# Two attention units share one row maximum; GpSimd folds their row sum and multiplies the factors

## The chip, the core and the metric

The kernel runs as one program on one core of a Trainium2 chip. Five engines work in parallel, each on its own list of instructions: TensorE (PE: matrix products; PEld: its weight loads), VectorE (DVE), ScalarE (ACT), GpSimd (POOL), and SyncE (SP), which starts most DMAs. They wait for each other by semaphores that an instruction raises when it is done. The metric is the time of one execution on the device, in microseconds (us): the median of three runs of the kernel before is 1157.66 us (1156.83 to 1158.05).

## The reference

Input x has 4 images of 64 channels, 56 x 56 pixels. Four layers follow each other: a convolution of which the partial sums over 16 products are clipped, rounded, summed and wrapped to 8 bits; self-attention over the 3136 pixels of an image; a depthwise and a pointwise convolution with batch norms and cuts of weak channels; and a mixture of 8 experts of which 2 are taken for each image. Only the attention matters here:

```
q = einsum('dc,bcn->bdn', wq, xf) + bq      # 8 x 3136 per image
k = einsum('dc,bcn->bdn', wk, xf) + bk
v = einsum('oc,bcn->bon', wv, xf) + bv      # 64 x 3136
energy = einsum('bdi,bdj->bij', q, k)       # 3136 x 3136
attn = softmax(energy, axis=-1)
out = einsum('bij,bci->bcj', attn, v)
x = gamma * out + x
```

The softmax runs over j for a fixed i, and the product with v sums over i. So v, which belongs to i, can carry the row's denominator: it is scaled by it ahead of the product.

## The kernel before, in words

For each image b there is an attention stage and then an "image round", in which the convolutions of the next image and the layers behind this image's attention are worked off. The attention of an image is cut into 25 tiles t of 128 rows i (64 in the last), and each row of 3136 keys j into 7 units u of 448 keys. All lists are written out by hand; nothing is scheduled.

For a unit, TensorE makes the scores in one of four PSUM banks of `work` (`e_step`, L873; banks are taken in turn, so the scores of unit u+4 wait for the exponential of unit u). VectorE takes the row maximum of the 448 scores, negated (`row_max`, L1206), and ScalarE writes exp(score - maximum) to `probs` and sums the row at the same time (L673; in the trace this is an ACTIVATE with an ACTIVATION_READ_ACCUMULATOR behind it). Every unit has a maximum and a row sum of its own.

Behind the seven units VectorE takes the best maximum of the row (`row_top`, L1212), and ScalarE makes seven factors exp(maximum of the unit - best maximum) (L678). In the next tile, behind the maximum of its unit 2, VectorE works off `row_total` for the tile before: the sum of row sums times factors (L1218, two instructions in the trace: the sum and the read of its accumulator), the reciprocal (L1221) and the factors times the reciprocal, `v_factor` (L1223). GpSimd waits for `v_factor` and multiplies the tile's v with each unit's factor, in two instructions for units 0 to 3 and 4 to 6 (`scale_v`, L620; its output lies in the buffer `rounded`). TensorE then multiplies `v_scaled` with `probs` (`o_step`, L884); in its list the first quarter of these products of tile t stands behind the scores of tile t+1, the other three between the scores of tile t+2. `probs` has two buffers, taken in turn by the tiles. At an image's end `row_total`, `scale_v` and the last products follow each other without other work between, and then the image round begins.

Of the kernel before, what the change touches and what calls it, by code (L numbers as in the profile page):

```python
# [14 lines left out]
ALU = mybir.AluOpType  # L15
# [9 lines left out]
P = 128  # L25
# [43 lines left out]
EXPS = NE * NT  # L69
PAIRS = NSUB * NT  # L70
# [104 lines left out]
def build(nc, t_in, out):  # L175
# [6 lines left out]
    with ExitStack() as ctx:  # L182
# [3 lines left out]
        def sem(name):  # L186
# [68 lines left out]
        neg_max = sb("neg_max", [P, 2, NE])  # L255
        neg_top = sb("neg_top", [P, 2, 1])
        row_sum = sb("row_sum", [P, 2, NE])
        factor = sb("factor", [P, 2, NE])
        weighed = sb("weighed", [P, NE])
        denom = sb("denom", [P, 1])  # L260
        inv_denom = sb("inv_denom", [P, 1])
        v_factor = sb("v_factor", [P, 2, NE])

        v_scaled = rounded[:].rearrange("p a h n -> p (a h n)").bitcast(F32)[:, 4 * CH:4 * CH + 2 * NE * C].rearrange(
            "p (a u o) -> p a u o", a=2, u=NE)
# [44 lines left out]
        den_done, inv_done, vf_done, v_ready, o_mm = (  # L310
            sem("den_done"), sem("inv_done"), sem("vf_done"), sem("v_ready"), sem("o_mm"))
# [97 lines left out]
        def energy_bank(place, u):  # L409

            return (NE * place + u) % WBANKS

# [139 lines left out]
        def _(pool):  # L552
# [55 lines left out]

            def scale_v(b, t, odd, rows=P):

                n = b * NT + t
                pool.wait_ge(vf_done, n + 1)
                if t == 0:
                    pool.wait_ge(v_done, NSUB * (b + 1))
                if t >= 2:
                    pool.wait_ge(o_mm, n * NSUB - NSUB)
# [21 lines left out]
        def _(act):  # L638
# [28 lines left out]
            def tile(b, t, rows=P):  # L667
                n, odd = b * NT + t, t % 2
                for u in range(NE):
                    act.wait_ge(max_done, n * NE + u + 1)  # L670
                    if t >= 2:
                        act.wait_ge(o_mm, n * NSUB + u // 2 + 1 - 2 * NSUB)
                    act.activation(probs[0:rows, odd, u], work[0:rows, energy_bank(t % TURN, u), 0:KEYS], ACT.Exp,  # L673
                                   bias=neg_max[0:rows, odd, u:u + 1],
                                   accum_out=row_sum[0:rows, odd, u:u + 1]).then_inc(exp_done, 1)
# [82 lines left out]
        def _(pe):  # L758
# [118 lines left out]
            def o_step(b, t, s):  # L877
# [4 lines left out]
                for h in range(2):  # L882
                    u, n, at = (2 * s + h, KEYS, 0) if s < WHOLE else (NE - 1, REST, REST * h)
                    mm = pe.matmul(acc[C * h:C * h + C, s, 0:n], v_scaled[0:rows, odd, u, :], probs[0:rows, odd, u, at:at + n],  # L884
                                   start=(t == 0), stop=(t == NT - 1))
# [154 lines left out]
        def _(dve):  # L1040
# [162 lines left out]
            def row_max(b, t, u, rows):  # L1203

                dve.wait_ge(e_mm, b * EXPS + t * NE + u + 1)
                dve.tensor_reduce(neg_max[0:rows, t % 2, u:u + 1], work[0:rows, energy_bank(t % TURN, u), 0:KEYS], AX.X,  # L1206
                                  ALU.max, negate=True).then_inc(max_done, 1)

            def row_top(b, t, rows):
                k, odd = b * NT + t, t % 2  # L1210
                dve.wait_ge(max_done, k * NE + NE)
                dve.tensor_reduce(neg_top[0:rows, odd], neg_max[0:rows, odd], AX.X, ALU.min).then_inc(top_done, 1)  # L1212

            def row_total(b, t, rows):

                k, odd = b * NT + t, t % 2
                dve.wait_ge(factor_done, k + 1)
                dve.tensor_tensor_reduce(weighed[0:rows], row_sum[0:rows, odd], factor[0:rows, odd], 1.0, 0.0,  # L1218
                                         ALU.mult, ALU.add, denom[0:rows]).then_inc(den_done, 1)
                dve.wait_ge(den_done, k + 1)  # L1220
                dve.reciprocal(inv_denom[0:rows], denom[0:rows]).then_inc(inv_done, 1)  # L1221
                dve.wait_ge(inv_done, k + 1)
# [209 lines left out]
            for b in range(B):  # L1432
                for t in range(NT):
                    tile(b, t, P if t < NT - 1 else LASTROWS)
                row_total(b, NT - 1, LASTROWS)
                residual(b)
# [21 lines left out]
```

## Time and profile before

| | |
|---|---|
| median of 3 runs | 1157.66 us |
| the profiled execution | 1161.72 us, span of its instructions 1160.0 us |
| busy, share of the span | PE 86%, DVE 69%, ACT 70%, POOL 17% |
| attention of the four images | some 120 us each, from about 156, 388, 648 and 908 us |
| mean granted clock of TensorE | 0.945 |

The profile lists every instruction with its start, its length and the idle time of its engine before it. Instructions of one engine overlap a little: the next may start before the one in front has ended, so that the step from start to start is shorter than the length. An instruction that waits for a result of its own engine starts only behind that one's end. The shares are means over stages that are limited by different engines.

### The profile page before, as it was taken

The page shows a single profiled execution, that of the slowest core. Times are in us where ns is not written, and L with a number is a line of the kernel's source. Part 1 is how long each engine was busy: PE and PEld are TensorE (multiplying, and loading weights), DVE is VectorE, ACT ScalarE, POOL GpSimd, SP SyncE. Part 2 cuts the span into 40 slices and gives each one's busy share as a digit, 9 for nine tenths or more (in the row PEclk, how much of TensorE's full clock was granted, in tenths as well). Part 3 has the DMA queues.
Part 4 walks back from the last instruction along what each step waited for, and adds up shares of the span by engine and source line. Part 5 has one row for each costly group of instructions (what it writes and reads, how often), then busy time and mean ns, then how long its engine had stood idle before and what let it go on. Part 6 is the DMA issues. An engine that isn't in the chain of part 4 may idle for free.

```text
span 1160.0 us, 20367 instructions
## 1 busy us (share of the span) xinstructions
PE 1000.2 (86%) x7112; PEld 444.5 (38%) x7112; DVE 800.9 (69%) x1976; ACT 815.6 (70%) x1971; POOL 197.9 (17%) x277
## 2 busy tenths in 40 slices
PE   0677679998776799998888899998888899999998
PEld 0345323333333333345444333345444333344443
DVE  7466569998766699988544699958444699974200
ACT  0564669996776699976765799976765799942311
POOL 0032112225111122250011222210011222210000
PEclk9998879997988699999999899999999899999999
DMA  7993870001539910012420593012420500001400
GB/s 239 293 284 86 318 213 1 2 1 51 140 103 267 334 31 1 2 51 81 121 72 8 123 385 84 2 50 82 121 72 8 122 2 1 1 2 44 100 8 21
DMA packets 86949, 113.96 MB, mean 98 GB/s; under 512 B 7919, under 2 KB 72703, under 8 KB 86847
## 3 DMA queue, kind: packets, MB, share of 16 engines
q1 hardware_dynamic: 84464, 109.79, 33.1%
q10 hardware_dynamic: 2382, 2.88, 0.8%
q8 instruction: 56, 0.92, 0.3%
q14 instruction: 47, 0.38, 0.1%
HBM read 51.10 MB, written 48.11 MB: 86 GB/s over the span
## 4 chain that ended last, share of the span: by engine, by line
PE 31%; ACT 22%; issue 9%; DVE 4%; POOL 0%; DVEq 0%; ACTq 0%; POOLq 0%
ACT probs L673 17%; PE acc L968 16%; PE work L818 3%; PE acc L884 3%; PE work L843 2%; PE acc L984 2%; PE work L873 2%; PE acc L830 1%; ACT rounded L650 1%; ACT factor L678 1%; DVE rounded L1190 1%; PE work L952 1%; PE work L930 1%; DVE probs L1239 1%; ACT probs L657 1%
## 5 line engine op out<-in xcount | busy, mean ns | idle before, releaser
L673 ACT ACTIVATE probs<-work,neg_max 128x448 f32<-128x448 f32 (+1 forms) x700 | 433.5, 643 | 13.2 <-DVE neg_max L1206 13.2
L1206 DVE TENSOR_REDUCE neg_max<-work 128x1 f32<-128x448 f32 (+1 forms) x700 | 392.8, 615 | 13.2 <-PE work L873 13.1
L884 PE MATMUL acc<-probs,rounded 128*64 128x448 f32 (+3 forms) x1600 | 334.6, 500 | 2.4 <-POOL rounded L620 2.1
L650 ACT ACTIVATE rounded<-work 128x784 int16<-128x784 f32 x264 | 210.4, 821 | 114.8 <-PE work L818 109.9
L873 PE MATMUL work<-k,q 96*64 96x448 bf16 x1372 | 249.2, 383 | 25.2 <-POOL k L606 9.8
L1190 DVE TENSOR_SCALAR rounded<-rounded 128x784 bf16<-128x784 int16 x288 | 140.6, 497 | 127.1 <-ACT rounded L650 126.8
L818 PE MATMUL work<-front,w_lhs 96*64 96x392 bf16 x1056 | 152.2, 366 | 55.4 <-DVE probs L1239 18.9
L968 PE MATMUL acc<-x_hv,chosen 128*64 128x392 f32 x960 | 189.9, 499 | 0.0
L873 PEld LDWEIGHTS work<-k,q 96*64 96x64 bf16 x1372 | 78.4, 109 | 289.5 <-ACT probs L673 272.0
L620 POOL TENSOR_TENSOR rounded<-v_bias,v_factor 128x256 f32<-128x256 f32 (+1 forms) x200 | 107.8, 560 | 368.9 <-DVE v_factor L1223 332.5
L673 ACT ACTIVATION_READ_ACCUMULATOR probs<-work,neg_max 128x1 f32 (+1 forms) x700 | 150.9, 216 | 0.0
L884 PEld LDWEIGHTS acc<-probs,rounded 128*64 128x64 f32 (+1 forms) x1600 | 116.8, 138 | 32.9 <-issue 7.9
L830 PE MATMUL acc<-rounded,sel 128*64 128x392 bf16 x576 | 101.8, 360 | 25.2 <-DVE probs L1197 21.7
L818 PEld LDWEIGHTS work<-front,w_lhs 96*64 96x64 bf16 x1056 | 65.6, 117 | 122.7 <-issue 51.3
L710 ACT ACTIVATE probs<-acc,chosen 128x392 f32<-128x392 f32 x64 | 43.2, 674 | 88.0 <-PE acc L968 88.0
L968 PEld LDWEIGHTS acc<-x_hv,chosen 128*64 128x64 f32 x960 | 73.6, 138 | 43.8 <-issue 36.6
L606 POOL TENSOR_TENSOR q<-probs 96x784 bf16<-96x784 f32 x16 | 26.7, 1671 | 292.6 <-ACT probs L665 292.6
L1239 DVE SCALAR_TENSOR_TENSOR probs<-work,qk_bias,probs 96x784 f32<-96x784 f32 x29 | 29.9, 1030 | 59.8 <-ACT probs L657 59.8
L1373 DVE SCALAR_TENSOR_TENSOR shared<-acc,b_gated,shared 128x392 f32<-128x392 f32 x16 | 9.8, 615 | 81.3 <-PE acc L984 81.3
L1279 DVE SCALAR_TENSOR_TENSOR dw_y<-x_pad,dw_w,dw_y 128x784 f32<-128x784 f32 x64 | 64.5, 1028 | 0.0
L830 PEld LDWEIGHTS acc<-rounded,sel 128*64 128x64 bf16 x576 | 39.2, 117 | 64.2 <-issue 40.6
L657 ACT ACTIVATE probs<-work,qk_bias_m,part_mask 96x784 bf16<-96x784 f32 x29 | 29.0, 1001 | 44.7 <-PE work L843 44.7
(193 smaller groups left out, 747.8 us busy)
## 6 DMA issues: line engine op xcount, KB each, us to landing
front<-im2col SPq DMA_DIRECT2D x288, 152.2 KB, 3.2
im2col<-parts SPq DMA_DIRECT2D x27, 1218.0 KB, 17.7
im2col<-parts SPq DMA_DIRECT2D x18, 609.0 KB, 8.1
x_hv<-x SPq DMA_DIRECT2D x24, 406.0 KB, 8.0
front<-x SPq DMA_DIRECT2D x8, 406.0 KB, 8.5
out<-shared SPq DMA_DIRECT2D x32, 98.0 KB, 2.2
xf<-in_x SPq DMA_DIRECT2D x6, 406.0 KB, 16.1
x_hv<-in_L_conv_w ACTq DMA_DIRECT2D x1, 2304.0 KB, 15.5
```

Of the source, the lines that this page charges most:

```text
L620: pool.tensor_tensor(v_scaled[0:rows, odd, lo:hi], vt, f, ALU.mult).then_inc(v_ready, 1)
L650: act.activation(rounded[:, m % RING], ring_banks(b, "main", m), ACT.Copy).then_inc(round_done, 1)
L673: act.activation(probs[0:rows, odd, u], work[0:rows, energy_bank(t % TURN, u), 0:KEYS], ACT.Exp, bias=neg_max[0:rows, odd, u:u + 1], accum ...
L710: act.activation(hidden[:, i % 4, :], acc[:, CONV_BANK + i % 2, 0:CH], ACT.Silu, bias=chosen[:, e % 2, ex, AT_BIAS:AT_BIAS + 1], scale=cho ...
L818: mm = pe.matmul(out[C * half:C * half + C, h], w0_lhs[:, g, half, :], img[:, h, :, 0:W], start=True, stop=True)
L830: mm = pe.matmul(acc[C * h:C * h + C, L0_BANK, 0:CH], sel[:], clipped[:, j % RING, h], start=(g == 0), stop=(g == NPAIR - 1))
L873: mm = pe.matmul(work[r:r + C, energy_bank(t % TURN, u), 0:KEYS], queries[:, t * P + r:t * P + r + C], rhs, start=True, stop=True)
L884: mm = pe.matmul(acc[C * h:C * h + C, s, 0:n], v_scaled[0:rows, odd, u, :], probs[0:rows, odd, u, at:at + n], start=(t == 0), stop=(t == N ...
L968: mm = pe.matmul(acc[C * half:C * half + C, CONV_BANK + i % 2, 0:CH], chosen[:, e % 2, ex, to:to + C], taps(src, slice(0, P), at, c + NSUB ...
L1190: dve.tensor_scalar(clipped[:, m % RING], rounded[:, m % RING], QMIN, QMAX, ALU.max, ALU.min)\
L1206: dve.tensor_reduce(neg_max[0:rows, t % 2, u:u + 1], work[0:rows, energy_bank(t % TURN, u), 0:KEYS], AX.X, ALU.max, negate=True).then_inc( ...
L1279: dve.scalar_tensor_tensor(out=dw_y[:, r0:r0 + n], in0=src, scalar=w, in1=dw_y[:, r0:r0 + n], op0=ALU.mult, op1=ALU.add).then_inc(tap_done, 1)
```

## The change

Units 0 and 1 get one maximum in common. Each still has its own maximum taken, into `neg_two`, and a new VectorE instruction takes the minimum of the two negated ones into column 0 of `neg_max`; both exponentials use it, and units 2 to 6 have columns 1 to 5 (`column_of`). Maxima, row sums and factors thus have 6 columns and not 7. The exponentials of units 0 and 1 no longer sum their rows. Their common row sum is made so: GpSimd adds the two units' `probs` (448 columns), folds the result to 224 and to 112 columns (`pair_sum`), and VectorE sums the last 112 (in `row_total`). `row_total` moves from behind unit 2 to behind unit 1, and the reciprocal stays behind unit 2, in a function of its own (`row_inverse`). The factors are multiplied with the reciprocal by GpSimd, at the head of `scale_v`, which splits its six columns in 3 and 3. In GpSimd's list a tile's `pair_sum` stands behind `scale_v` of the tile before.

```diff
+            def pair_sum(b, t, odd, rows=P):
+                n = b * NT + t
+                pool.wait_ge(exp_done, n * NE + 2)
+                if n > 0:
+                    pool.wait_ge(pair_done, n)
+                pool.tensor_tensor(pair_add[0:rows], probs[0:rows, odd, 0], probs[0:rows, odd, 1], ALU.add).then_inc(pair_step, 1)
+                for k in (1, 2):
+                    to = KEYS >> k
+                    pool.wait_ge(pair_step, 3 * n + k)
+                    pool.tensor_tensor(pair_add[0:rows, 0:to], pair_add[0:rows, 0:to], pair_add[0:rows, to:2 * to], ALU.add)\
+                        .then_inc(pair_step, 1)
...
             def scale_v(b, t, odd, rows=P):
                 n = b * NT + t
+                pool.wait_ge(inv_done, n + 1)
+                if t >= 2:
+                    pool.wait_ge(o_mm, n * NSUB - NSUB)
+                pool.tensor_scalar(v_factor[0:rows, odd], factor[0:rows, odd], inv_denom[0:rows, odd], None, ALU.mult)\
+                    .then_inc(vf_done, 1)
                 pool.wait_ge(vf_done, n + 1)
...
-                for lo, hi in ((0, NSUB), (NSUB, NE)):
+                for lo, hi in ((0, NF // 2), (NF // 2, NF)):
...
             for b in range(B):
-                for t in range(NT - 1):
-                    scale_v(b, t, t % 2)
+                pair_sum(b, 0, 0)
+                for t in range(1, NT):
+                    scale_v(b, t - 1, (t - 1) % 2)
+                    pair_sum(b, t, t % 2, P if t < NT - 1 else LASTROWS)
...
-                                   bias=neg_max[0:rows, odd, u:u + 1],
-                                   accum_out=row_sum[0:rows, odd, u:u + 1]).then_inc(exp_done, 1)
+                                   bias=neg_max[0:rows, odd, at:at + 1],
+                                   accum_out=None if u < 2 else row_sum[0:rows, odd, at:at + 1])\
+                       .then_inc(exp_done, 1)
...
+                if u < 2:
+                    dve.tensor_reduce(neg_two[0:rows, u:u + 1], scores, AX.X, ALU.max, negate=True).then_inc(two_done, 1)
+                else:
+                    dve.tensor_reduce(neg_max[0:rows, odd, at:at + 1], scores, AX.X, ALU.max, negate=True).then_inc(max_done, 1)
+                if u == 1:
+                    dve.wait_ge(two_done, (b * NT + t) * 2 + 2)
+                    dve.tensor_tensor(neg_max[0:rows, odd, 0:1], neg_two[0:rows, 0:1], neg_two[0:rows, 1:2], ALU.min)\
+                       .then_inc(max_done, 1)
...
             def row_total(b, t, rows):
                 k, odd = b * NT + t, t % 2
+                dve.wait_ge(pair_step, 3 * k + 3)
+                dve.tensor_reduce(row_sum[0:rows, odd, 0:1], pair_add[0:rows, 0:KEYS // 4], AX.X, ALU.add).then_inc(pair_done, 1)
                 dve.wait_ge(factor_done, k + 1)
+                dve.wait_ge(pair_done, k + 1)
                 dve.tensor_tensor_reduce(weighed[0:rows], row_sum[0:rows, odd], factor[0:rows, odd], 1.0, 0.0,
                                          ALU.mult, ALU.add, denom[0:rows]).then_inc(den_done, 1)
...
-                dve.tensor_scalar(v_factor[0:rows, odd], factor[0:rows, odd], inv_denom[0:rows], None, ALU.mult)\
-                   .then_inc(vf_done, 1)
+            def row_inverse(b, t, rows):
+                dve.wait_ge(den_done, b * NT + t + 1)
+                dve.reciprocal(inv_denom[0:rows, t % 2], denom[0:rows]).then_inc(inv_done, 1)
...
+                    if u == 1 and t > 0:
+                        row_total(b, t - 1, P)
                     if u == 2 and t > 0:
-                        row_total(b, t - 1, P)
+                        row_inverse(b, t - 1, P)
```

VectorE's list in the middle of an attention stage before, from unit 3 of one tile to unit 3 of the next (ISA is the weighed sum and the read of its accumulator; L1206 the maxima, in `neg_max`):

```order
L1206 TENSOR_REDUCE neg_max<-work 128x1 [waits e_mm] x4
L1212 TENSOR_REDUCE neg_top<-neg_max 128x1 [waits max_done]
L1206 TENSOR_REDUCE neg_max<-work 128x1 [waits e_mm] x3
L1218 ISA weighed,denom<-row_sum,factor 128x7 [waits factor_done]
L1218 ISA denom 128x1
L1221 RECIPROCAL inv_denom<-denom 128x1 [waits den_done]
L1223 TENSOR_SCALAR v_factor<-factor,inv_denom 128x7 [waits inv_done]
```

The same stretch of VectorE's list after the change (the sum over 112 columns reads `pair_add`, which lies in the buffer `rounded`):

```order
L1239 TENSOR_REDUCE neg_max<-work 128x1 [waits e_mm] x4
L1248 TENSOR_REDUCE neg_top<-neg_max 128x1 [waits max_done]
L1237 TENSOR_REDUCE neg_two<-work 128x1 [waits e_mm] x2
L1242 TENSOR_TENSOR neg_max<-neg_two 128x1 [waits two_done]
L1254 TENSOR_REDUCE row_sum<-rounded 128x1 [waits pair_step]
L1257 ISA weighed,denom<-row_sum,factor 128x6 [waits pair_done,factor_done]
L1257 ISA denom 128x1
L1239 TENSOR_REDUCE neg_max<-work 128x1 [waits e_mm]
L1262 RECIPROCAL inv_denom<-denom 128x1 [waits den_done]
```

Two instructions are new, the minimum behind unit 1 and the sum behind it; the weighed sum has moved ahead of unit 2, the reciprocal follows unit 2, and the factors' multiplication is gone from this list.

GpSimd's list before, at the start of an image's attention (two of the last instructions that make q and k, then three tiles of `scale_v`):

```order
L606 TENSOR_TENSOR q<-probs 96x2x392 [waits qk_h2]
L606 TENSOR_TENSOR k<-probs 96x2x392 [waits qk_h2]
L620 TENSOR_TENSOR rounded<-v_bias,v_factor 128x256 [waits v_done,vf_done,qk_done]
L620 TENSOR_TENSOR rounded<-v_bias,v_factor 128x192
L620 TENSOR_TENSOR rounded<-v_bias,v_factor 128x256 [waits vf_done]
L620 TENSOR_TENSOR rounded<-v_bias,v_factor 128x192
```

One tile of GpSimd's list after the change, in the middle of a stage: factors and v products of a tile, then the three adds of the next:

```order
L636 TENSOR_SCALAR v_factor<-factor,inv_denom 128x6 [waits o_mm,inv_done]
L644 TENSOR_TENSOR rounded<-v_bias,v_factor 128x192 [waits vf_done]
L644 TENSOR_TENSOR rounded<-v_bias,v_factor 128x192
L623 TENSOR_TENSOR rounded<-probs 128x448 [waits pair_done,exp_done]
L627 TENSOR_TENSOR rounded<-rounded 128x224 [waits pair_step]
L627 TENSOR_TENSOR rounded<-rounded 128x112 [waits pair_step]
```

GpSimd has six instructions a tile and not two, the head of them now waits for VectorE's reciprocal, and the adds of a tile stand behind the v products of the tile before.

## Rows read from the trace of the kernel before

**Rows 1.** Costliest groups: line, engine, operation | busy us, mean ns | idle before, releaser.
```profile
L673 ACT ACTIVATE probs<-work,neg_max 128x448 f32<-128x448 f32 (+1 forms) x700 | 433.5, 643 | 13.2 <-DVE neg_max L1206 13.2
L1206 DVE TENSOR_REDUCE neg_max<-work 128x1 f32<-128x448 f32 (+1 forms) x700 | 392.8, 615 | 13.2 <-PE work L873 13.1
L873 PE MATMUL work<-k,q 96*64 96x448 bf16 x1372 | 249.2, 383 | 25.2 <-POOL k L606 9.8 <-ACT probs L673 6.2
```
**Rows 2.** Stretch of the second image's attention: length, busy us per engine, clock, DMA.
```profile
388.00:508.00 120.00, 115.90 (x749) 42.11 (x751) 110.09 (x300) 115.56 (x378) 29.55 (x53) 0.95 0.19 53
```
**Rows 3.** Timeline of ScalarE within a tile: start us, length us, line, operation.
```profile
422.90 0.22 ACT L673 ACTIVATION_READ_ACCUMULATOR probs<-work,neg_max 128x1 f32 x1
422.99 0.31 ACT L678 ACTIVATE factor<-neg_max,neg_top 128x7 f32<-128x7 f32 x1
423.18 0.65 ACT L673 ACTIVATE probs<-work,neg_max 128x448 f32<-128x448 f32 x1
423.69 0.22 ACT L673 ACTIVATION_READ_ACCUMULATOR probs<-work,neg_max 128x1 f32 x1
```
**Rows 4.** Timeline of VectorE over one tile, from unit 3 to unit 3.
```profile
424.38 2.21 DVE L1206 TENSOR_REDUCE neg_max<-work 128x1 f32<-128x448 f32 x4
426.62 0.16 DVE L1212 TENSOR_REDUCE neg_top<-neg_max 128x1 f32<-128x7 f32 x1
426.70 1.72 DVE L1206 TENSOR_REDUCE neg_max<-work 128x1 f32<-128x448 f32 x3
428.34 0.16 DVE L1218 CUSTOM_DVE_ANT_0 weighed<-row_sum,factor 128x7 f32<-128x7 f32 x1
428.42 0.08 DVE L1218 DVE_READ_ACCUMULATOR2_ANT denom<- 128x1 f32 x1
428.54 0.17 DVE L1221 RECIPROCAL inv_denom<-denom 128x1 f32<-128x1 f32 x1
428.74 0.23 DVE L1223 TENSOR_SCALAR v_factor<-factor,inv_denom 128x7 f32<-128x7 f32 x1
428.88 0.62 DVE L1206 TENSOR_REDUCE neg_max<-work 128x1 f32<-128x448 f32 x1
```
**Rows 5.** Timeline of GpSimd at the same place; in brackets its idle time before.
```profile
429.05 1.08 POOL L620 TENSOR_TENSOR rounded<-v_bias,v_factor 128x256 f32<-128x256 f32 x2 [3.42 <-DVE v_factor L1223]
```
**Rows 6.** Two lines of VectorE in other stages: ns min/median/max, starts, form.
```profile
L1312 DVE TENSOR_TENSOR stat<-stat x4: 147/148/151, 350.4 to 1069.0; 128x1 f32<-128x1 f32 x4
L1290 DVE TENSOR_REDUCE stat<-dw_y x8: 954/956/964, 331.2 to 1050.7; 128x1 f32<-128x784 f32 x8
```
**Rows 7.** Groups of GpSimd by shape, columns as in rows 1.
```profile
L620 POOL TENSOR_TENSOR rounded<-v_bias,v_factor 128x256 f32<-128x256 f32 x96 | 58.9, 614 | 357.3 <-DVE v_factor L1223 320.8 <-issue 36.4
L620 POOL TENSOR_TENSOR rounded<-v_bias,v_factor 128x192 f32<-128x192 f32 x96 | 48.6, 507 | 0.0
...
L606 POOL TENSOR_TENSOR q<-probs 96x784 bf16<-96x784 f32 x16 | 26.7, 1671 | 292.6 <-ACT probs L665 292.6
L596 POOL TENSOR_TENSOR xf<-xf,parts 128x1680 f32<-128x1680 f32 x6 | 19.6, 3262 | 0.5
...
L567 POOL TENSOR_SCALAR_AFFINE_SELECT half_mask<-half_mask 96x1 f32<-96x1 f32 x1 | 0.2, 182 | 0.0
```
**Rows 8.** Timeline of GpSimd, three instructions that each wait for the one before.
```profile
77.72 1.59 POOL L590 CAST parts<-xf 128x1680 bf16<-128x1680 f32 x1 [74.47 <-DMA xf<-in_x]
79.40 3.26 POOL L596 TENSOR_TENSOR xf<-xf,parts 128x1680 f32<-128x1680 f32 x1
82.72 1.60 POOL L590 CAST parts<-xf 128x1680 bf16<-128x1680 f32 x1
```
**Rows 9.** Timeline in an image round: GpSimd and VectorE at the same moment.
```profile
362.33 1.66 POOL L606 TENSOR_TENSOR q<-probs 96x784 bf16<-96x784 f32 x1 [17.09 <-ACT probs L665]
362.34 1.66 DVE L1337 TENSOR_TENSOR route<-route 1x1 f32<-1x1 f32 x1
```
**Rows 10.** Timeline of VectorE at the end of the second image's attention.
```profile
504.18 0.16 DVE L1218 CUSTOM_DVE_ANT_0 weighed<-row_sum,factor 64x7 f32<-64x7 f32 x1 [1.04 <-ACT factor L678]
```

More of the change, by code:

```diff
@@ L69 @@
 EXPS = NE * NT
+NF = NE - 1
 PAIRS = NSUB * NT
@@ L254, in build @@
         h1, h2 = halves[:, 0:2], halves[:, 2:4]
-        neg_max = sb("neg_max", [P, 2, NE])
+        neg_max = sb("neg_max", [P, 2, NF])
+        neg_two = sb("neg_two", [P, 2])
         neg_top = sb("neg_top", [P, 2, 1])
-        row_sum = sb("row_sum", [P, 2, NE])
-        factor = sb("factor", [P, 2, NE])
-        weighed = sb("weighed", [P, NE])
+        row_sum = sb("row_sum", [P, 2, NF])
+        factor = sb("factor", [P, 2, NF])
+        weighed = sb("weighed", [P, NF])
         denom = sb("denom", [P, 1])
[L261 to L265, printed above, removed]
+        inv_denom = sb("inv_denom", [P, 2, 1])
+        v_factor = sb("v_factor", [P, 2, NF])
+        idle = rounded[:].rearrange("p a h n -> p (a h n)").bitcast(F32)[:, 4 * CH:]
+        v_scaled = idle[:, 0:2 * NF * C].rearrange("p (a u o) -> p a u o", a=2, u=NF)
+        pair_add = rounded[:].rearrange("p a h n -> p (a h n)").bitcast(F32)[:, 2 * CH:2 * CH + KEYS]
         x2_pad = sb("x2_pad", [P, HROWS + 2, PITCH])
@@ L309, in build @@
             sem("e_mm"), sem("max_done"), sem("top_done"), sem("exp_done"), sem("factor_done"))
-        den_done, inv_done, vf_done, v_ready, o_mm = (
-            sem("den_done"), sem("inv_done"), sem("vf_done"), sem("v_ready"), sem("o_mm"))
+        two_done, pair_step, pair_done, den_done, inv_done, vf_done, v_ready, o_mm = (
+            sem("two_done"), sem("pair_step"), sem("pair_done"), sem("den_done"), sem("inv_done"), sem("vf_done"), sem("v_ready"), sem("o_mm"))
         x2_done, halo_in, tap_done, y_done = sem("x2_done"), sem("halo_in"), sem("tap_done"), sem("y_done")
@@ L411, in energy_bank, with column_of @@
             return (NE * place + u) % WBANKS
+        def column_of(u):
+            return max(u - 1, 0)
         def tiny_bank(b):
@@ L614, in scale_v @@
                     pool.wait_ge(v_done, NSUB * (b + 1))
-                if t >= 2:
-                    pool.wait_ge(o_mm, n * NSUB - NSUB)
-                for lo, hi in ((0, NSUB), (NSUB, NE)):
+                for lo, hi in ((0, NF // 2), (NF // 2, NF)):
                     vt = v_bias[0:rows, t:t + 1, :].broadcast_to([rows, hi - lo, C])
@@ L883, in o_step @@
                     u, n, at = (2 * s + h, KEYS, 0) if s < WHOLE else (NE - 1, REST, REST * h)
-                    mm = pe.matmul(acc[C * h:C * h + C, s, 0:n], v_scaled[0:rows, odd, u, :], probs[0:rows, odd, u, at:at + n],
+                    mm = pe.matmul(acc[C * h:C * h + C, s, 0:n], v_scaled[0:rows, odd, column_of(u), :], probs[0:rows, odd, u, at:at + n],
                                    start=(t == 0), stop=(t == NT - 1))
@@ L1205, in row_max @@
                 dve.wait_ge(e_mm, b * EXPS + t * NE + u + 1)
-                dve.tensor_reduce(neg_max[0:rows, t % 2, u:u + 1], work[0:rows, energy_bank(t % TURN, u), 0:KEYS], AX.X,
-                                  ALU.max, negate=True).then_inc(max_done, 1)
+                at, odd = column_of(u), t % 2
+                scores = work[0:rows, energy_bank(t % TURN, u), 0:KEYS]
+                if u < 2:
[6 more added lines that the diff above has]
+                       .then_inc(max_done, 1)
             def row_top(b, t, rows):
                 k, odd = b * NT + t, t % 2
-                dve.wait_ge(max_done, k * NE + NE)
+                dve.wait_ge(max_done, k * NF + NF)
                 dve.tensor_reduce(neg_top[0:rows, odd], neg_max[0:rows, odd], AX.X, ALU.min).then_inc(top_done, 1)
@@ L1435, in _ @@
                 row_total(b, NT - 1, LASTROWS)
+                row_inverse(b, NT - 1, LASTROWS)
                 residual(b)
```

6 lines of the change are left out of this document (2 added, 4 removed).

## The prediction, made before the changed kernel had run

> **What bounds the kernel now.** I read the costliest groups first, then the stretch of one image's attention, then the timelines of ScalarE, VectorE and GpSimd over one tile. The groups say where the time is: 700 exponentials on ScalarE and 700 row maxima on VectorE, and each of the two waited for its supplier only 13.2 us in the whole execution [rows 1]. The stretch says that in one image's attention both are nearly full: VectorE is busy 110.09 and ScalarE 115.56 of 120 us, while GpSimd has 29.55 [rows 2]. Four images of 25 tiles make 100 tiles.
>
> The timelines give one tile's length. On VectorE the first of four maxima starts at 424.38 and the same place of the next tile at 428.88: 4.50 us [rows 4]. The reader should see that no row in between has an idle time behind it. Taken as steps from start to start: four maxima up to the top 2.24, of which 4 x 0.53 is their own rate (four in 2.21, each 0.615 long) and 0.12 is the wait for the last one's end; the top 0.08; three maxima 1.64; the weighed sum 0.08; its accumulator read 0.12; the reciprocal 0.20; the factors 0.14. Sum 4.50. In the accumulator read and the reciprocal some 0.04 and 0.12 are the wait for the own result, since without one the next row starts some 0.08 before the end of this one (the top is 0.16 long and takes a step of 0.08).
>
> ScalarE is just as full: an exponential runs 0.51 until its accumulator read, the read 0.09 until the next instruction, the factor 0.19 [rows 3]; 7 x 0.60 + 0.19 = 4.39, and with a few steps a little longer 4.50. So two engines bound the attention together: to make a tile shorter both have to give up time.
>
> **The change part by part.** *ScalarE.* Units 0 and 1 lose their accumulator reads: 2 x 0.09 = 0.18 a tile. Its list falls to 4.50 - 0.18 = 4.32. The factor over 6 columns and not 7 is worth nothing that a row could show.
>
> *VectorE.* It loses the factors' multiplication, 0.14, and the two own-result waits of the old block, since the reciprocal now stands behind the maximum of unit 2 and nothing on VectorE reads its result. It gains a minimum over one column and a sum over 112 columns, each with a wait for an own result: the minimum for unit 1's maximum, the weighed sum for the new sum. Prices: the wait behind unit 1 as at the top, 0.12; the minimum is a tensor-tensor over 128x1, 148 ns long [rows 6], a step of 0.07; the sum over 112 lies between the top's 7 columns in 160 ns [rows 4] and 784 columns in 956 ns [rows 6], that is 160 + 105 x (796/777) = 268 ns, and with 0.03 of waiting 0.30 until the weighed sum. The list in its new order: units 0 and 1 with the wait 1.06 + 0.12; minimum 0.07; sum 0.30; weighed 0.08; its read 0.08; unit 2 0.54; reciprocal 0.08; units 3 to 6 and the wait 2.24; top 0.08. Sum 4.65: VectorE alone now needs 0.15 more than a tile took, and ScalarE's gain cannot be used.
>
> *GpSimd* multiplies v after the factors today, in 1.08 a tile, and idles 3.42 for them [rows 5]. It gains the multiplication over 6 columns and three adds of 448, 224 and 112 columns. No row has these adds. Low: as many ns per column as 784 columns, 1671/784 = 2.13, give 784 x 2.13 = 1.67 us for the three. High: the straight line through 784 columns (1671) and 1680 (3262) has 1.776 per column and 0.28 a piece, 1.07 + 0.67 + 0.47 = 2.22. The v products themselves, 256 in 614 and 192 in 507 [rows 7], have 1.67 per column, and the line through them gives 0.93 + 0.56 + 0.37 = 1.87. I take 2.05, between that and the high end, because the v products read repeated operands and the nearest plain adds are the long ones. The factors: the select of 96x1 takes 182 ns, and the line of the v products ends at 507 - 186 x 1.67 = 196 for 6 columns [rows 7]; VectorE needs for the like a step of 0.14 and a length of 0.23 [rows 4], which I take as the bounds; 0.18. The Trainium skill (GPSIMD Engine Reference, section Performance versus the Vector engine) has 4497 ns for an add over 2048 columns; an estimate in proportion from that page would be 1.72 for the three adds, and by it VectorE's list alone would set the pace and the kernel end near 1173.
>
> *The loop.* Decisive is not GpSimd's sum but its place: factors and v products of tile t-1 wait for the reciprocal, the adds of tile t stand behind them on the same queue, and VectorE's sum for tile t waits for the adds before unit 2 of the next tile and the next reciprocal. Once round, from reciprocal to reciprocal: reciprocal 0.16, on to GpSimd 0.08 (the factors' row ends at 428.74 + 0.23 = 428.97 [rows 4], GpSimd starts at 429.05 [rows 5]), factors 0.18 and wait 0.08, two v products of 192 columns 0.98 (2 x 0.51 with 0.04 of overlap), adds 2.05 with two waits of 0.08 (between dependent GpSimd rows 0.09 and 0.06 stand [rows 8]; 0.15 together), back to VectorE 0.08, then sum 0.30, weighed 0.16, unit 2 0.54. Without the adds that is 2.71, with them 4.76. It is longer than VectorE's list of 4.65, so the loop sets the pace and VectorE idles 0.11 in front of its sum.
>
> What hides the rest: unit 0's exponential must now wait for the shared maximum, 1.18 + 0.15 + 0.08 = 1.41 after unit 0's maximum began instead of 0.61 + 0.08 = 0.69 (0.08 again for the step from engine to engine). Queued behind it are the other exponentials, and TensorE's scores of unit 4, which need unit 0's bank. That exponential is over at 1.41 + 0.65 = 2.06, the scores are there at 2.06 + 0.08 + 0.38 [rows 1] = 2.52, and VectorE comes to unit 4 at 1.18 + 0.07 + 0.30 + 0.16 + 0.54 + 0.08 + 0.53 = 2.86. The cover is 0.34; if it were gone, each tenth lost there would cost 10 us over 100 tiles. TensorE's products of v come earlier, not later: GpSimd begins them 0.54 + 0.16 + 0.08 + 0.18 + 0.08 = 1.04 after unit 2's maximum began, today 429.05 - 427.80 = 1.25 (two steps of 0.55 behind 426.70) [rows 4, 5].
>
> *Sum.* A tile grows by 4.76 - 4.50 = 0.26; 24 tile lengths lie between an image's first and last tile: 6.24. At an image's end VectorE today waits 1.04 for the last factors [rows 10]; then the sum of the last tile waits for GpSimd: 3.76 from the last but one reciprocal, less VectorE's remaining 2.48, is 1.28, and 0.30 for the sum itself: 0.54 more. Per image 6.78, four images 27.1. The profiled execution took 1161.7 us (span 1160.0), 4 above the median of 1157.7; on the median the forecast is 1184.8, **1185 us**.
>
> **The rivals.**
> *A, VectorE's list alone.* If the adds cost 1.87 or less, the loop is at most 4.58 and VectorE's 4.65 sets the pace: 0.15 x 24 = 3.6 and some 0.2 to 0.4 at the end, four times: 1173 to 1174. For it speaks the slope of the v products, against it the longer plain adds.
>
> *B, a slower GpSimd.* With adds at 2.22 the loop is 4.93, four times (0.43 x 24 + 0.71) = 44: 1202; with the factors at 0.23 it is 4.98 and 1207. There is a further mechanism: a tensor-tensor of VectorE over 1x1, started 0.01 after a GpSimd tensor-tensor of 1.66, took 1.66 itself [rows 9], against 148 ns for the like alone [rows 6]; it ended with the other. The new minimum is such an instruction, and GpSimd's adds run when it is due (it is wanted 3.58 after the reciprocal, the last add ends at 3.68). If it only waits for the add that runs, the sum behind it waits for the same add and nothing is lost. If it slips in between two adds, the next add may wait 0.15 for it: up to 0.08 more than the pause there, 8 us in all.
> The Trainium skill (SBUF — State Buffer, section Who interferes with whom) says that a VectorE instruction with two SBUF inputs and a GpSimd instruction that reads SBUF block each other for the whole instruction, whoever starts first; the row agrees, with 1.66 us. By that rule the weighed sum, too, has two such inputs, but GpSimd is waiting for the reciprocal then.
>
> *C, faster.* If ScalarE alone set the pace, a tile would take 4.32 and the kernel 0.18 x 100 = 18 us less: 1140. It decides from where VectorE's list is below 4.50. For it speaks that ScalarE is the fullest engine by rows 2; against it, VectorE's rows have no idle time to give, and what is added to them (0.12 + 0.07 + 0.30) is more than what is taken away (0.14 + 0.04 + 0.12).
>
> *D, no change.* The two additions would have to cost 0.15 less than their nearest rows say, and the adds at most 1.79.
>
> **How the numbers follow.** Forecast 0.45, A 0.25, B 0.22, C 0.04, D 0.02, and 0.02 beyond. The range reaches from a little below A to the upper end of B: 1170 to 1208. Slower holds the forecast, A, B and what lies beyond; a change under 0.2% (2.3 us, about what a measurement of this kernel can tell from none) and a gain hold D and C: faster 0.04, same 0.03, slower 0.93.
>
> **What would show it.** The maxima in an image's middle should come round every 4.7 to 4.8 us; ScalarE should have 500 accumulator reads, not 700, and idle some 0.4 a tile, mostly before unit 0's exponential, released by VectorE's minimum. VectorE's sum over 112 columns should be about 0.27 long and have some 0.1 of idle time before it, ended by GpSimd's last add; if it has none, A is right, and if it has 0.3 or more, B. The three adds should be near 1.0, 0.6 and 0.4, and the minimum often longer than 0.15, ending with a GpSimd row. The forecast is wrong if the tile is 4.5 or shorter, or if the idle time of VectorE stands before a maximum and TensorE ended it: then the cover of unit 4 was too thin.

## The result, and the profile after

The changed kernel takes 1213.94 us (median of 4 runs, 1210.64 to 1218.89) beside 1157.24 (4 runs, 1156.3 to 1158.05) of the kernel before: a ratio of 1.0494, 95% interval 1.0452 to 1.0536, some 57 us slower. The forecast was 1185 and its range ended at 1208. So the sign was right, and the cost came out twice as large as forecast (57 and not 27 us).

The profiled execution took 1210.64 us (span 1208.9 us). First the stretch of the second image's attention of the changed kernel (columns as in [rows 2]), then its costliest groups.

```profile
397.00:529.20 132.20, 122.20 (x751) 42.40 (x749) 119.32 (x325) 115.53 (x328) 88.64 (x152) 0.95 0.17 46
```
```profile
L700 ACT ACTIVATE probs<-work,neg_max 128x448 f32<-128x448 f32 (+1 forms) x700 | 422.8, 633 | 62.3 <-DVE neg_max L1242 60.2
L1239 DVE TENSOR_REDUCE neg_max<-work 128x1 f32<-128x448 f32 (+1 forms) x500 | 281.3, 614 | 2.0 <-PE work L901 1.6
L1237 DVE TENSOR_REDUCE neg_two<-work 128x1 f32<-128x448 f32 (+1 forms) x200 | 115.5, 619 | 10.6 <-PE work L901 10.6
L700 ACT ACTIVATION_READ_ACCUMULATOR probs<-work,neg_max 128x1 f32 (+1 forms) x500 | 103.4, 207 | 0.0
```

The stretch, from the first maximum to the last v product, takes 132.2 us; that of before, cut at round numbers, took 120.0 [rows 2], and by the same marks 119.0. ScalarE is busy for the same 115.5 us in it, so it now has 17 us to spare; GpSimd went from 29.6 to 88.6. In the groups the exponentials wait 60.2 us for the new minimum (L1242), 13.2 before [rows 1]. VectorE's maxima wait for TensorE 12.2 us in all, 13.1 before [rows 1]; so VectorE's lost time isn't lost at a maximum. It can be seen only in the timeline of VectorE over one tile of the changed kernel (columns as in [rows 4]):

```profile
425.20 2.20 DVE L1239 TENSOR_REDUCE neg_max<-work 128x1 f32<-128x448 f32 x4
427.43 0.16 DVE L1248 TENSOR_REDUCE neg_top<-neg_max 128x1 f32<-128x6 f32 x1
427.53 1.16 DVE L1237 TENSOR_REDUCE neg_two<-work 128x1 f32<-128x448 f32 x2
428.72 0.37 DVE L1242 TENSOR_TENSOR neg_max<-neg_two 128x1 f32<-128x1 f32 x1
429.11 0.27 DVE L1254 TENSOR_REDUCE row_sum<-rounded 128x1 f32<-128x112 f32 x1
429.52 0.17 DVE L1257 CUSTOM_DVE_ANT_0 weighed<-row_sum,factor 128x6 f32<-128x6 f32 x1
429.62 0.08 DVE L1257 DVE_READ_ACCUMULATOR2_ANT denom<- 128x1 f32 x1
429.62 0.62 DVE L1239 TENSOR_REDUCE neg_max<-work 128x1 f32<-128x448 f32 x1
430.15 0.15 DVE L1262 RECIPROCAL inv_denom<-denom 128x1 f32<-128x1 f32 x1
430.22 0.60 DVE L1239 TENSOR_REDUCE neg_max<-work 128x1 f32<-128x448 f32 x1
```

From unit 3 at 425.20 to unit 3 at 430.22 are 5.02 us, 4.50 before [rows 4]. The view marks no idle time in these rows, and yet two places are odd. The minimum over one column is 0.37 long, where a like one took 0.148 [rows 6]; and from the start of the sum over 112 columns (0.27 long) to the weighed sum it is 0.41, so there 0.14 passes without work.

GpSimd at the same place (in brackets its idle time), and its groups by shape, columns as in [rows 7]:

```profile
425.38 0.31 POOL L636 TENSOR_SCALAR v_factor<-factor,inv_denom 128x6 f32<-128x6 f32 x1 [1.33 <-DVE inv_denom L1262]
425.77 0.97 POOL L644 TENSOR_TENSOR rounded<-v_bias,v_factor 128x192 f32<-128x192 f32 x2
426.70 1.14 POOL L623 TENSOR_TENSOR rounded<-probs 128x448 f32<-128x448 f32 x1
427.92 1.16 POOL L627 TENSOR_TENSOR rounded<-rounded 128x224 f32<-128x224 f32 x2
430.41 0.31 POOL L636 TENSOR_SCALAR v_factor<-factor,inv_denom 128x6 f32<-128x6 f32 x1 [1.33 <-DVE inv_denom L1262]
```
```profile
L623 POOL TENSOR_TENSOR rounded<-probs 128x448 f32<-128x448 f32 x96 | 108.9, 1134 | 21.3 <-issue 18.0 <-ACT probs L700 3.4
L627 POOL TENSOR_TENSOR rounded<-rounded 128x224 f32<-128x224 f32 x96 | 63.2, 659 | 7.5
L627 POOL TENSOR_TENSOR rounded<-rounded 128x112 f32<-128x112 f32 x96 | 40.4, 420 | 7.5
L636 POOL TENSOR_SCALAR v_factor<-factor,inv_denom 128x6 f32<-128x6 f32 x96 | 29.6, 308 | 134.9 <-DVE inv_denom L1262 134.9
```

The last add ends at 427.92 + 1.16 = 429.08, the minimum at 428.72 + 0.37 = 429.09, and VectorE's sum starts at 429.11. GpSimd then idles 1.33 for the next reciprocal. Adds, sum, weighed sum, unit 2, reciprocal, factors, v products, adds: this is the loop of the prediction, and it is longer than forecast.

### The profile page after: what moved, and what is told of

The parts are those of the page before. It is cut to its first block and busy times, and to the rows that moved or that the text cites. A ratio compares the mean times of both kernels' runs of the same rounds, so it can differ in the third digit from the quotient of the medians.

```text
span 1208.9 us, 20867 instructions
## 1 busy us (share of the span) xinstructions
PE 1021.1 (84%) x7112; PEld 441.3 (37%) x7112; DVE 836.7 (69%) x2076; ACT 814.4 (67%) x1771; POOL 435.2 (36%) x677
## 5 line engine op out<-in xcount | busy, mean ns | idle before, releaser
L700 ACT ACTIVATE probs<-work,neg_max 128x448 f32<-128x448 f32 (+1 forms) x700 | 422.8, 633 | 62.3 <-DVE neg_max L1242 60.2
L1239 DVE TENSOR_REDUCE neg_max<-work 128x1 f32<-128x448 f32 (+1 forms) x500 | 281.3, 614 | 2.0 <-PE work L901 1.6
L901 PE MATMUL work<-k,q 96*64 96x448 bf16 x1372 | 239.1, 383 | 50.3 <-ACT probs L700 26.3
L912 PEld LDWEIGHTS acc<-probs,rounded 128*64 128x64 f32 (+1 forms) x1600 | 107.5, 139 | 53.0 <-POOL rounded L644 23.3
L1237 DVE TENSOR_REDUCE neg_two<-work 128x1 f32<-128x448 f32 (+1 forms) x200 | 115.5, 619 | 10.6 <-PE work L901 10.6
L623 POOL TENSOR_TENSOR rounded<-probs 128x448 f32<-128x448 f32 (+1 forms) x100 | 113.4, 1134 | 21.3 <-issue 18.0
L627 POOL TENSOR_TENSOR rounded<-rounded 128x224 f32<-128x224 f32 (+1 forms) x200 | 107.9, 539 | 15.7
L700 ACT ACTIVATION_READ_ACCUMULATOR probs<-work,neg_max 128x1 f32 (+1 forms) x500 | 103.4, 207 | 0.0
L644 POOL TENSOR_TENSOR rounded<-v_bias,v_factor 128x192 f32<-128x192 f32 (+1 forms) x200 | 97.3, 507 | 8.3
L636 POOL TENSOR_SCALAR v_factor<-factor,inv_denom 128x6 f32<-128x6 f32 (+1 forms) x100 | 30.8, 308 | 138.7 <-DVE inv_denom L1262 134.9
```

The costliest lines, as they stand in the source:

```text
L623: pool.tensor_tensor(pair_add[0:rows], probs[0:rows, odd, 0], probs[0:rows, odd, 1], ALU.add).then_inc(pair_step, 1)
L627: pool.tensor_tensor(pair_add[0:rows, 0:to], pair_add[0:rows, 0:to], pair_add[0:rows, to:2 * to], ALU.add)\
L901: mm = pe.matmul(work[r:r + C, energy_bank(t % TURN, u), 0:KEYS], queries[:, t * P + r:t * P + r + C], rhs, start=True, stop=True)
L1237: dve.tensor_reduce(neg_two[0:rows, u:u + 1], scores, AX.X, ALU.max, negate=True).then_inc(two_done, 1)
L1239: dve.tensor_reduce(neg_max[0:rows, odd, at:at + 1], scores, AX.X, ALU.max, negate=True).then_inc(max_done, 1)
```

## The experiments

Theory L: the loop sets the pace. Its rivals: P, VectorE's minimum and GpSimd's adds cost each other time; V, VectorE's own list sets the pace. The ratios are to the kernel before, with 95% intervals. A tile is the median distance from one `neg_top` (VectorE's best maximum of a row) to the next in the middle of the stages, 4.49 in the kernel before and 5.02 in the changed one.

**e0: the changed kernel again**, beside the kernels of the next three experiments.

> The changed kernel itself, beside the others on one chip. Theory L (the loop from VectorE's reciprocal through GpSimd's factors, v products and adds back to VectorE's sum sets the pace): tiles of 5.02 us in the middle of a stage, 1211 to 1216 us. Every other theory expects the same; this run is the measure for the other three.

Measured: 1210.66 us (1209.0 to 1214.77), ratio 1.0463 (1.0437 to 1.049), tile 5.03. Followed: the result repeats, within some 4 us.

**e1: the minimum with one input.** The two maxima are reduced along the row, so that the instruction no longer reads two inputs.

```diff
-dve.tensor_tensor(neg_max[0:rows, odd, 0:1], neg_two[0:rows, 0:1], neg_two[0:rows, 1:2], ALU.min)\
-   .then_inc(max_done, 1)
+dve.tensor_reduce(neg_max[0:rows, odd, 0:1], neg_two[0:rows], AX.X, ALU.min).then_inc(max_done, 1)
```

> The minimum of the two maxima is a tensor_reduce over two columns, one SBUF input, and no tensor-tensor with two. Theory L: the minimum shrinks from 0.36 to 0.15 us, but the sum behind it still waits for the same last add of GpSimd; tiles stay at 5.02 and the time within 3 us of the changed kernel. Theory P (the minimum, held up by GpSimd's last add, makes the tile longer): 0.2 a tile back, tiles of 4.81, some 20 us faster than the changed kernel.

Measured: 1213.18 us (1211.89 to 1214.84), ratio 1.0483 (1.0465 to 1.0501), tile 5.03. VectorE's timeline in it:

```profile
424.56 0.15 DVE L1242 TENSOR_REDUCE neg_max<-neg_two 128x1 f32<-128x2 f32 x1
424.94 0.27 DVE L1253 TENSOR_REDUCE row_sum<-rounded 128x1 f32<-128x112 f32 x1 [0.23 <-POOL rounded L627]
425.36 0.17 DVE L1256 CUSTOM_DVE_ANT_0 weighed<-row_sum,factor 128x6 f32<-128x6 f32 x1
```

The minimum is 0.15 long, and behind it stands 0.23 of idle time that GpSimd's last add ends. In the changed kernel the same wait was hidden inside the long minimum. The shorter minimum brings the sum no earlier: the tile and the time are the same within 3 us, so P falls. Such a stretched row is a wait under another name.

**e2: two waits in the other order.** The weighed sum waits for ScalarE's factors and for VectorE's own new sum. The factors are there long before; the two waits change places.

```diff
-                dve.wait_ge(factor_done, k + 1)
                 dve.wait_ge(pair_done, k + 1)
+                dve.wait_ge(factor_done, k + 1)
```

> The weighed sum waits first for the new row sum and then for the factors, and not the other way round, so that the wait which is long over stands in the semaphore instruction by itself. Theory L: the step from the sum to the weighed sum falls from 0.41 to 0.30, the loop to 4.91 to 4.92, 10 us faster than the changed kernel. If the gap is not that wait but the factors coming late from ScalarE, it stays and so does the time.

Measured: 1204.28 us (1198.71 to 1206.42), ratio 1.0407 (1.0384 to 1.043), tile 4.92. VectorE's timeline in it:

```profile
427.43 0.38 DVE L1242 TENSOR_TENSOR neg_max<-neg_two 128x1 f32<-128x1 f32 x1
427.82 0.27 DVE L1254 TENSOR_REDUCE row_sum<-rounded 128x1 f32<-128x112 f32 x1
428.13 0.17 DVE L1257 CUSTOM_DVE_ANT_0 weighed<-row_sum,factor 128x6 f32<-128x6 f32 x1
```

From sum to weighed sum it is now 0.31 and not 0.41, and the tile is shorter by the same 0.10. The median of the kernel fell by 6.4 us against e0, where 10 had been expected; its four runs spread over 7.7 us, and the profiled execution, the one with these tiles, is the fastest of them. In the changed kernel's trace the wait for the sum stands in a semaphore instruction of its own, 21 ns long, ahead of the weighed sum; that instruction starts 38 ns after the sum's end, and the weighed sum 84 ns after it. With the order changed, the late wait belongs to the weighed sum itself.

**e3: one add fewer on GpSimd.** GpSimd folds to 224 columns, and VectorE sums those.

```diff
-                for k in (1, 2):
+                for k in (1,):
...
-                dve.tensor_reduce(row_sum[0:rows, odd, 0:1], pair_add[0:rows, 0:KEYS // 4], AX.X, ALU.add).then_inc(pair_done, 1)
+                dve.tensor_reduce(row_sum[0:rows, odd, 0:1], pair_add[0:rows, 0:KEYS // 2], AX.X, ALU.add).then_inc(pair_done, 1)
```

> GpSimd leaves out the last add (112 columns), and VectorE sums 224 columns. Theory L: the loop falls by 0.42 + 0.08 - 0.12 to 4.64; VectorE's own list is 4.71 without its waits and grows by 0.12 to 4.83, and now sets the pace: tiles of 4.83, some 18 us faster than the changed kernel (about 1195). Rival V (VectorE's list has set the pace all along): 0.12 longer, tiles of 5.14, 11 us slower than the changed kernel.

Measured: 1188.99 us (1185.77 to 1192.63), ratio 1.0279 (1.0252 to 1.0306), tile 4.82. VectorE's timeline, one tile apart, and GpSimd's factors:

```profile
424.48 0.16 DVE L1242 TENSOR_TENSOR neg_max<-neg_two 128x1 f32<-128x1 f32 x1
424.56 0.38 DVE L1254 TENSOR_REDUCE row_sum<-rounded 128x1 f32<-128x224 f32 x1
425.08 0.17 DVE L1257 CUSTOM_DVE_ANT_0 weighed<-row_sum,factor 128x6 f32<-128x6 f32 x1
...
429.30 0.16 DVE L1242 TENSOR_TENSOR neg_max<-neg_two 128x1 f32<-128x1 f32 x1
```
```profile
425.96 0.31 POOL L636 TENSOR_SCALAR v_factor<-factor,inv_denom 128x6 f32<-128x6 f32 x1 [1.63 <-DVE inv_denom L1262]
```

GpSimd has 0.50 less to do in the loop (420 ns and a pause), and the tile loses only 0.20, though VectorE's sum grew by 0.11. The minimum is back to 0.16 and the sum follows it at once: nothing on VectorE waits for GpSimd any more (its wait for its own sum, the one of e2, is still there). VectorE's list is the bound here, at 4.82, as Theory L had it. V, by which the tile would have grown to 5.14, falls. The kernel gained 22 us against e0, 18 of them in the stages.

**e6: VectorE's list by itself.** GpSimd makes one add over 112 columns in place of the three; the other columns of the two units' row sum are left out.

```diff
-                pool.tensor_tensor(pair_add[0:rows], probs[0:rows, odd, 0], probs[0:rows, odd, 1], ALU.add).then_inc(pair_step, 1)
-                for k in (1, 2):
+                pool.tensor_tensor(pair_add[0:rows, 0:KEYS // 4], probs[0:rows, odd, 0, 0:KEYS // 4], probs[0:rows, odd, 1, 0:KEYS // 4], ALU.add).then_inc(pair_step, 1)
+                for k in ():
...
```

> The changed kernel with GpSimd's three adds cut to a single one over 112 columns (it leaves out the other columns of the two units' row sum). Theory L: the loop falls to 3.1, VectorE's list alone sets the pace: tiles of 4.71, 29 us faster than the changed kernel, and still 20 us slower than the kernel before. Rival V (VectorE's list set the pace all along) expects no change, 1211.

Measured: 1178.44 us (1174.56 to 1184.44), ratio 1.0188 (1.0156 to 1.022), tile 4.71. Two rows of VectorE, one tile apart, and GpSimd's factors:

```profile
420.42 2.19 DVE L1239 TENSOR_REDUCE neg_max<-work 128x1 f32<-128x448 f32 x4
...
425.12 2.20 DVE L1239 TENSOR_REDUCE neg_max<-work 128x1 f32<-128x448 f32 x4
```
```profile
425.30 0.31 POOL L636 TENSOR_SCALAR v_factor<-factor,inv_denom 128x6 f32<-128x6 f32 x1 [2.96 <-DVE inv_denom L1262]
```

GpSimd has 2.96 us to spare, and the tile still takes 4.70, that is 0.2 more than before the change. This is the share of VectorE's list, wait for its own sum included: with the loop out of the way the change would still make the kernel 21 us slower.

**e7: e3 and e2 together**: a fold to 224 columns, and the waits in the order of e2.

> e2 and e3 together: the fold stops at 224 columns and the two waits of the weighed sum are swapped. Theory L: loop 4.53, VectorE's list 4.82 - 0.11 = 4.71 sets the pace: 10 us faster than e3, about 1179, and still slower than the kernel before by 20 us, since VectorE's list alone is longer than the tile was.

Measured: 1180.64 us (1179.31 to 1183.75), ratio 1.0201 (1.0179 to 1.0224), tile 4.71. The 0.11 of the wait comes off VectorE's list too (4.82 to 4.71), as it came off the loop. What is left of the change's cost here lies mostly in VectorE's list.

**e4: the factors' part alone**, on the kernel before: seven units with maxima and row sums of their own, GpSimd multiplies the factors, the weighed sum stands behind unit 1 and the reciprocal behind unit 2.

```diff
+                    if u == 1 and t > 0:
+                        row_total(b, t - 1, P)
                     if u == 2 and t > 0:
-                        row_total(b, t - 1, P)
+                        row_inverse(b, t - 1, P)
```

> One part of the change alone, on the kernel before: GpSimd multiplies the factors, the weighed sum stands behind unit 1 and the reciprocal behind unit 2; seven maxima and seven accumulator reads stay, and no adds. Theory L: VectorE's list falls to some 4.19, the loop is 2.6 (no adds, no row sum), so ScalarE's list of 4.49 sets the pace: the time of the kernel before within 3 us. Rival F (it is the factors' 0.31 on GpSimd that cost, by late v products): 0.1 to 0.2 a tile, 10 to 20 us slower than before.

Measured: 1155.17 us (12 runs, 1152.57 to 1157.28), ratio 0.9975 (0.9964 to 0.9986), tile 4.49; run again as **e9**, 1154.54 us (9 runs), ratio 0.9977 (0.996 to 0.9994), tile 4.50.

> The kernel of e4 once more, for the same question: near 1155, with the stretch after the first image near 114 us if it belongs to the kernel, anywhere from 110 to 114 if not.

Followed: a quarter of a per cent faster, but not in the tile, which ScalarE still sets: in the trace it has no idle time between two tiles' factors and the steps of the kernel before (0.52 from an exponential to its read, 0.09 on), and VectorE now waits twice a tile, 0.125 ahead of unit 0 and 0.108 ahead of the weighed sum. The gain lies in the first tiles of a stage: from the second `neg_top` to the fifth it takes 14.3 to 14.9 us in e4, 14.7 to 15.7 before. In the tiles behind them VectorE's 0.2 us are real, and worth nothing while ScalarE's list stays as long.

**e5: one unit folded, no shared maximum.** On top of e4, unit 0 keeps its own maximum and loses its accumulator read; GpSimd folds its 448 columns to 224 and 112 behind the v products, and VectorE sums the 112 behind unit 0 of the next tile. The first and last lines are put in short here.

```diff
+fold = probs[odd, 0][0:224] + probs[odd, 0][224:448]; fold[0:112] += fold[112:224]    # GpSimd, fold_unit
...
-accum_out=row_sum[0:rows, odd, u:u + 1]
+accum_out=None if u == 0 else row_sum[0:rows, odd, u:u + 1]
...
+dve.tensor_reduce(row_sum[0:rows, odd, 0:1], fold[0:rows, 0:KEYS // 4], AX.X, ALU.add)    # row_fold, behind u == 0
```

> The kernel of e4, and unit 0 alone, with a maximum of its own, gives up its accumulator read: GpSimd folds its 448 columns to 224 and 112, VectorE sums the 112 behind unit 0 of the next tile. Theory L: ScalarE 4.49 - 0.09 = 4.40, VectorE 4.30, loop 3.7: ScalarE sets the pace with 4.40, 8 to 9 us faster than the kernel before (about 1149). If GpSimd's folding slows the others by itself, no gain or a loss.

Measured: 1141.02 us (5 runs, 1140.5 to 1144.0), ratio 0.9864 (0.9847 to 0.9881), tile 4.39; run again as **e8**, 1145.88 us (3 runs, 1140.15 to 1146.31), ratio 0.9887 (0.9845 to 0.9929), tile 4.39.

> The kernel of e5 once more, for a second profile. In e5 the attention stages gave 7.7 us against e4, and the stretches between them another 8, the one after the first image 110.0 against 114.2 us at a granted clock of 0.86 against 0.78. If that surplus belongs to the kernel, the stretch is near 110 again and the time near 1141; if it is the clock of one execution, the stretch may be 112 to 114 and the time nearer 1149.

VectorE's timeline over one tile of e5, and two factors of ScalarE:

```profile
420.31 0.26 DVE L1235 TENSOR_REDUCE row_sum<-rounded 128x1 f32<-128x112 f32 x1
420.49 0.62 DVE L1224 TENSOR_REDUCE neg_max<-work 128x1 f32<-128x448 f32 x1
421.02 0.16 DVE L1242 CUSTOM_DVE_ANT_0 weighed<-row_sum,factor 128x7 f32<-128x7 f32 x1
...
423.94 0.16 DVE L1230 TENSOR_REDUCE neg_top<-neg_max 128x1 f32<-128x7 f32 x1
424.16 0.62 DVE L1224 TENSOR_REDUCE neg_max<-work 128x1 f32<-128x448 f32 x1
424.70 0.26 DVE L1235 TENSOR_REDUCE row_sum<-rounded 128x1 f32<-128x112 f32 x1
```
```profile
420.42 0.38 ACT L696 ACTIVATE factor<-neg_max,neg_top 128x7 f32<-128x7 f32 x1
...
424.81 0.39 ACT L696 ACTIVATE factor<-neg_max,neg_top 128x7 f32<-128x7 f32 x1
```

From sum to sum and from factor to factor it is 4.39. This version beats both kernels, the one before by 1.1 to 1.4%. It takes from the change what ScalarE can use (one accumulator read less), leaves out what holds VectorE up (the minimum, the wait ahead of it, the wait between sum and weighed sum: unit 1 now stands between the two), and keeps unit 0's exponential free of unit 1's maximum.

**e10: the kernel before again**, beside e8 and e9.

> The kernel before, as a run of its own with a profile: 1157 to 1158, tiles of 4.49, the stretch after the first image 113.5 us if it belongs to the kernel, anywhere from 110 to 114 if not.

Measured: 1156.59 us (9 runs, 1154.13 to 1159.52), ratio 1.0001 (0.9987 to 1.0014). So a ratio of 0.9975 with its interval is a difference that this measurement can tell.

What stays open of e5: its tile explains 24 x 4 x 0.10 = 9.6 us (the four stages together take 476.0 us before and 465.9 in e5), and it gained 11.5 to 16.6. Part of the rest lies outside the stages, in the round behind the first image, which took 113.5 us in both profiles of the kernel before, and of which e5 and e4 show these stretches (columns as in [rows 2]):

```profile
269.40:379.40 110.00, 74.25 (x618) 38.39 (x620) 76.67 (x152) 71.39 (x94) 22.47 (x12) 0.86 0.65 188
```
```profile
270.90:385.10 114.20, 80.96 (x619) 41.48 (x620) 76.68 (x152) 71.74 (x94) 22.61 (x12) 0.78 0.63 186
```

The work is the same; TensorE ran it at a granted clock of 0.86 in e5 and of 0.78 in e4. The clock's values repeat (e8 as e5, e9 as e4), but the changed kernel showed 111.8 us in one execution and 114.2 in another, and e3 and e6 109.8 at 0.84. Why the clock follows the kernel here isn't settled, nor is it shown that it alone makes the stretch shorter.

## Why the prediction was wrong, and where it was right

The forecast's mechanism held: the loop sets the pace (e1, e2, e3), and VectorE's list stands close behind it (e6). The step that failed is the price of the loop, 5.03 and not 4.76: three of its terms were too small, the adds (2.21 for 2.05), the factors (0.31 for 0.18) and the wait for the own sum (0.14 for 0.03). The starts and ends of the stages were too small as well. Read from the timelines of the changed kernel above, from reciprocal to reciprocal:

| step | forecast us | measured us |
|---|---|---|
| reciprocal until the factors start | 0.24 | 0.26 |
| factors and wait | 0.26 | 0.39 |
| two v products | 0.98 | 0.93 |
| three adds, their waits, on to VectorE | 2.28 | 2.41 |
| sum until the weighed sum | 0.30 | 0.41 |
| weighed sum until unit 2 | 0.16 | 0.10 |
| unit 2 until the reciprocal | 0.54 | 0.53 |
| loop | 4.76 | 5.03 |

- **The adds.** Forecast 2.05, bounds 1.67 and 2.22; the rows have 1.134 + 0.659 + 0.420 = 2.21. That is the straight line through the long adds (1.07, 0.67, 0.47) in the sum. The line of the v products, which drew the value down, is another operation's: two v products of 192 columns run in 0.97, 507 ns each, and the plain adds' own slope is (1134 - 659)/224 = 2.1 ns a column with about 0.18 a piece. The Trainium skill (GPSIMD Engine Reference, section Performance versus the Vector engine) has 4497 ns for an add over 2048 columns, in proportion an estimate of 1.72 for the three; these rows don't agree, with 2.21. What fails is the proportion, not the long add: the line of these rows, drawn on to 2048 columns, gives an estimate of 0.18 + 2048 x 2.12 ns = 4.5 us, in which the 0.18 counts once and not three times. By 1.72 VectorE's list alone would have set the pace, which only the kernels with fewer adds show (e3, e6, e7).
- **The factors.** Forecast 0.18 within 0.14 and 0.23; measured 0.308. The bounds were VectorE's row and a select that reads no second tile. On GpSimd the multiplication by a column costs more than the step (0.14), the length (0.23) or the select (0.18) said.
- **The wait for the own sum.** Forecast as one wait of 0.03, measured 0.14 (0.41 less 0.27); e2 shows that 0.10 of it come from the order in which two waits are written. The order of instructions in the section on the change shows both waits on the weighed sum, so the place was there to be seen; its price was not.
- **VectorE's list.** Forecast 4.65, measured 4.70 in e6: 0.11 more for the same wait, 0.07 less for the read, which starts together with unit 2. The two misses partly cancel, which was luck. The claim that it alone makes the kernel slower was right.
- **The starts and ends of the stages.** From the first maximum to the last v product the four stages took 119.4, 119.0, 119.0 and 118.6 us in the profile before and 133.1, 132.2, 132.5 and 133.3 after: 55.0 in all. 46.8 of it are 24 tiles a stage (forecast 25.0; 0.53 for each would be 51, but the step from the second `neg_top` to the third already took 5.8 to 6.7 before and takes 5.7 to 6.5 after), 2.1 lie ahead of the first top, for which nothing had been set (the first tile's exponentials, too, wait for the minimum), and 6.1 behind the last top (forecast 2.2: the last tile goes once more through the slower GpSimd). In two images a fallen clock lies over the end as well, which there took 0.9 and 1.5 longer than in e0; it is told below. The stretches between the stages took 6.1 less in this execution, so the two profiled executions lie 48.9 apart. The medians lie 56.7 apart, as the profiled execution of before, with 1161.72, was slower than its median and that of after the fastest of its four; e0 and e10, both near their medians, lie 54.6 apart, 51.7 of it in the stages.
- **The minimum.** It was forecast to be often longer than 0.15, ending with a GpSimd row, and to cost nothing if it only waits for the add that the sum waits for. It is 0.36 in the median, and e1 shows that it costs nothing. The Trainium skill (SBUF — State Buffer, section Who interferes with whom) says that such an instruction with two inputs in SBUF is blocked by a GpSimd instruction that reads SBUF and was first; the rows agree: 0.37 with two inputs beside the last add, 0.15 with one input in e1, and 0.16 with two inputs in e6, where GpSimd is idle then. But one sign of the prediction could not work beside it: no idle time ahead of VectorE's sum was to show that A is right, and in the changed kernel it is 0.02, as the wait stands inside the minimum, while A is wrong. Only e1 brings the wait out, with 0.23.
- **ScalarE and the cover of unit 4.** 500 accumulator reads, as forecast; its idle time is 0.51 a tile where 0.4 had been set, before unit 0's exponential and released by the minimum. VectorE's maxima wait no longer for TensorE than before, so the cover held.
- **The range.** The adds met their high end (2.21 of 2.22), the factors crossed theirs (0.31 over 0.23), and the wait for the own sum had no range at all. The sum of the high ends that rival B took was 4.98; the 0.11 of the wait alone makes it 5.09. The price of an operation that no row shows had been bounded by rows of other operations, and those bounds were treated as hard.

## What to carry to other kernels

Work given to an idle engine is not free when its result comes back within the same round: write down the loop from engine to engine, with each handover and each instruction's fixed part, and compare it with the fullest engine's list. Give the idle engine less before giving up the idea: folding less there and summing more here took 22 us back (e3), and one unit folded without the shared maximum made the kernel faster than before (e5). Whether GpSimd's adds ahead of its factors would break the loop was not tried. Where a VectorE instruction has two waits, write the one that comes last first, and look at the gap ahead of it (e2, e7).

## What the runs showed of the hardware

- Two waits ahead of one VectorE instruction: the late one cost 0.14 as a separate instruction (the changed kernel) and 0.03 on the instruction itself (e2).
- A wait can look like work: the two-input minimum of VectorE was 0.37 long and ended with GpSimd's add; with one input it was 0.15 and 0.23 of idle time followed (e1).
- TensorE's granted clock at a stage's end. Of the changed kernel, the last products of the fourth image, in two executions (the first pair of rows is the profile of the result, the second e0; each a timeline row and its window):

```profile
1070.64 4.40 PE L912 MATMUL acc<-probs,rounded 64*64 64x448 f32 x16 [1.85 <-POOL rounded L644]
```
```profile
1070.60:1075.10 4.50, 4.46 (x18) 1.88 (x20) 0.02 (x1) 0.00 (x0) 0.36 (x1) 0.63 0.00 0
```
```profile
1073.96 2.85 PE L912 MATMUL acc<-probs,rounded 64*64 64x448 f32 x16 [1.86 <-POOL rounded L644]
```
```profile
1073.90:1076.90 3.00, 2.94 (x18) 1.39 (x20) 0.05 (x1) 0.00 (x0) 0.39 (x1) 1.00 0.00 0
```

The same 16 products behind the same idle time of 1.85 took 4.40 at a mean granted clock of 0.63, between the levels of 1.2 and 2.4 GHz, in the one execution, and 2.85 at the full 2.4 GHz in the other. At the end of the first image they took 3.72 behind 1.10 of idle time in the first execution, and 2.85 behind 1.09 in e0. So the clock can be low behind such a wait in one execution and full in another; that the length of the wait decides isn't shown.
